# Keys and values of two token tiles from seven block products instead of eight, in a linear-attention and mixture-of-experts kernel

## The chip, the core and the metric

One core of a Trainium2 chip runs one program. TensorE (PE) multiplies matrices, VectorE (DVE) and ScalarE (ACT) work on tiles in SBUF and PSUM, GpSimd (POOL) works on SBUF and issues indirect DMAs, SyncE (SP) issues the other DMAs. The metric is the device time of one execution in microseconds (us), as the median of several runs.

## What is computed

x has 2 x 4096 tokens of 512 numbers, all in float32. The reference, cut to what matters:

```python
xn = layernorm(x)
qkv = relu(einsum('bnc,oc->bno', xn, qkv_weight))        # q, k, v: 32 heads of 16
vk = einsum('bnhe,bnhd->bhed', concat([v, 1]), k)        # per batch and head, over all tokens
att = einsum('bhed,bnhd->bnhe', vk, q); att = att[..., :16] / (att[..., 16:] + 1e-15)
y = att @ proj_weight.T + proj_bias
s = sigmoid(xn @ enc_w + enc_b); cont = s @ s2c_w + s2c_b  # 64 numbers per token
comb = top-2 of softmax(relu(cont @ r_w1 + r_b1) @ r_w2 + r_b2), weights made to sum to 1
moe = sum over the 2 chosen experts of comb * (relu(cont @ e_w1 + e_b1) @ e_w2 + e_b2)
dec = sigmoid(sigmoid(moe @ c2s_w + c2s_b) @ dec_w + dec_b)
out = x + y + layernorm(dec) * ln_g + ln_b
```

## The kernel before

Every float32 operand of a large product is split into a high part (rounded to the type fp32r) and a low part (the rest), and a product is made of three matmuls: high by high, high by low, low by high. ACT writes the high part with a copy or a relu, DVE subtracts it to get the low part.

The program has four stages, one block of code each, with an instruction list per engine that is run in order; semaphores tie the engines together.

- Stage A (`front`): 16 blocks of 512 tokens. Each block of x is normalised, turned by TensorE (four chunks of 128 features, `turn`), split into `xs` (2 x 4 x 512 per partition), multiplied by the encoder weights, and sent through the router. `xs` is stored to a scratch in HBM. The order of one chunk is: TensorE transposes into PSUM (`bT`, two banks), ACT writes the high part (L409), DVE the low part (L602). The first chunk groups of a block's encoder product wait chunk by chunk for the low part (`xl_out`).
- Stage B (`keyvalue`): 64 tiles of 128 tokens, four to a block, in the order `KV_ORDER`. For each tile n, TensorE makes the keys and the values (`key_value`, 12 matmuls of 512 columns each: 4 chunks by 3 passes) into three PSUM banks used in turn (`bK`), ACT writes their relu as the high part (`kh` L967, `v` L971), DVE the low part from the PSUM bank (`kl` L1067, `v` L1073), and TensorE adds the tile's outer products (`outer`, 8 matmuls of 258 columns, L1029 and L1030) to four more banks (`bA`). Beside the tiles, DVE ranks the tokens by expert in the first 14 tiles (`dispatch_dve`), and from tile 13 on GpSimd scatters the tokens' contents to their slots with 128 indirect DMAs (`scatter`, L942): one after a tile's key low part, two after its value low part. Tiles 32 to 40 also carry the closing of the first batch: totals (`totals`), a masked turn (`turn_pe`, `turn_act`, `turn_dve` at tile 34), four products with the projection weight (`project_pe`, `project_act`, `project_dve` at tiles 36 to 39, all through one PSUM bank `bX`), and a spread (`spread_pe` at tile 40). The projection weight is split in tiles 20 to 23 (L997, L1102).
- Stage C (`experts`): 39 groups of 512 slots through their expert.
- Stage D: queries, attention output, decoder, final norm.

In stage B SP loads a block's `xs` as soon as the values of the block two before are made (L920).

## Time and profile before

| | |
|---|---|
| median of 3 runs | 1907.64 us (1907.30 to 1907.71) |
| the profiled execution | 1907.61 us, its span in the profile 1905.9 us |
| TensorE busy | 1869.9 us, 98% of the span |
| VectorE, ScalarE, GpSimd busy | 1073.4, 744.6, 403.2 us (56%, 39%, 21%) |
| mean granted TensorE clock | 0.994 |
| stage A, B, C, D | about 0 to 486, 486 to 902, 902 to 1097, 1097 to 1906 us |

A matmul's record is longer than its share of the engine: it is pipelined, so what counts is the distance from one start to the next. The same holds, less strongly, for DVE and ACT instructions that wait for nothing. Idle time of an engine is given with what released it; an idle engine that is not the bottleneck costs nothing.

### The profile page before, as it was taken

Reading aid. Unit: us, or ns where it says so; the run is one execution under the profiler, and the core shown is the slowest. Engines: PE = TensorE matmul, PEld = TensorE weight load, DVE = VectorE, ACT = ScalarE, POOL = GpSimd, SP = SyncE. Lnnn points to the kernel's source line nnn. Section 1 sums busy time; section 2 is a strip of 40 time slices with the busy share of each in tenths; the row PEclk is TensorE's granted clock in tenths of the full one; section 3 lists DMA queues with packets and bytes.
Section 4 is the critical chain, followed back from the end, with each engine's and each line's share of the span. In section 5 each row is a group of like instructions: output and inputs, shape, how many; then the busy total and the mean of one; then the engine's idle time right before and its main releaser. Section 6 shows DMA issues by size and latency. Waiting matters only on the chain. (4 is left out here: it accounts for less than half of the span.)

```text
span 1905.9 us, 24767 instructions
## 1 busy us (share of the span) xinstructions
PE 1869.9 (98%) x8924; PEld 1551.0 (81%) x8924; DVE 1073.4 (56%) x2006; ACT 744.6 (39%) x1249; POOL 403.2 (21%) x467
## 2 busy tenths in 40 slices
PE   7999999999999999999999999999999999999997
PEld 6888888888788888888788878888888888888886
DVE  6555556554542222222798755666666666666666
ACT  4544455554121222112787623333333333333333
POOL 2000000000004444430110042222322233333331
PEclk9999999999999999999999999999999999999999
DMA  6531332432122222220788532222222222222211
GB/s 228 220 139 69 148 142 107 183 145 92 69 89 86 79 102 103 105 102 20 216 245 264 181 105 72 95 94 93 94 94 94 89 80 84 91 88 90 95 50 67
DMA packets 91368, 219.50 MB, mean 115 GB/s; under 512 B 29984, under 2 KB 41072, under 8 KB 85104
## 3 DMA queue, kind: packets, MB, share of 16 engines
q1 hardware_dynamic: 82976, 209.36, 31.0%
q0 software_dynamic: 8272, 8.57, 1.7%
q8 instruction: 72, 1.18, 0.3%
q14 instruction: 48, 0.39, 0.1%
HBM read 146.84 MB, written 71.05 MB: 114 GB/s over the span
## 5 line engine op out<-in xcount | busy, mean ns | idle before, releaser
L108 PE MATMUL AB_E<-xs,enc_h 128*128 128x512 f32 x512 | 207.2, 405 | 1.1 <-DVE xs L602 1.1
L110 PE MATMUL AB_E<-xs,enc_h 128*128 128x512 f32 x512 | 200.4, 391 | 0.0
L1596 PE MATMUL D_D<-dec_h,rateh 128*128 128x512 f32 x512 | 200.1, 391 | 0.0
L109 PE MATMUL AB_E<-xs,enc_l 128*128 128x512 f32 x512 | 200.1, 391 | 0.0
L1597 PE MATMUL D_D<-dec_l,rateh 128*128 128x512 f32 x512 | 199.8, 390 | 0.0
L1598 PE MATMUL D_D<-dec_h,ratel 128*128 128x512 f32 x512 | 199.3, 389 | 0.0
L614 DVE TENSOR_TENSOR spl<-sp_t,sph 128x512 fp32r<-128x512 f32 x128 | 88.6, 692 | 195.8 <-ACT sph L422 195.8
L418 ACT ACTIVATE sp_t<-AB_E,cols 128x512 f32<-128x512 f32 x128 | 88.2, 689 | 224.4 <-PE AB_E L110 221.6
L942 POOL DMA_INDIRECT slots_scratch<-ctok,idx x128 | 123.4, 964 | 240.2 <-DVE v L1073 120.7
L1439 POOL DMA_INDIRECT ga<-eo_scratch,idx x64 | 66.1, 1032 | 484.9 <-DVE ratel L1702 466.1
L1495 ACT ACTIVATE rate<-D_Y,cols 128x512 f32<-128x512 f32 x128 | 88.1, 688 | 120.7 <-PE D_Y L1577 120.7
L1702 DVE TENSOR_TENSOR ratel<-rate,rateh 128x512 fp32r<-128x512 f32 x128 | 88.0, 687 | 63.6 <-ACT rateh L1503 63.6
L108 PEld LDWEIGHTS AB_E<-xs,enc_h 128*128 128x128 f32 x512 | 96.5, 188 | 22.7 <-DVE xs L602 5.3
L110 PEld LDWEIGHTS AB_E<-xs,enc_h 128*128 128x128 f32 x512 | 96.4, 188 | 21.0
L1598 PEld LDWEIGHTS D_D<-dec_h,ratel 128*128 128x128 f32 x512 | 96.1, 188 | 20.9
L1596 PEld LDWEIGHTS D_D<-dec_h,rateh 128*128 128x128 f32 x512 | 96.1, 188 | 20.9
L1597 PEld LDWEIGHTS D_D<-dec_l,rateh 128*128 128x128 f32 x512 | 96.1, 188 | 20.5
L109 PEld LDWEIGHTS AB_E<-xs,enc_l 128*128 128x128 f32 x512 | 96.7, 189 | 17.6
L1073 DVE SCALAR_TENSOR_TENSOR v<-AB_E,v 128x512 fp32r<-128x512 f32 x43 | 29.7, 692 | 118.7 <-ACT v L971 118.6
L1446 POOL TENSOR_TENSOR xd<-xd,bias 128x512 f32<-128x512 f32 x64 | 82.7, 1294 | 31.1 <-ACT q L1477 17.0
L372 POOL TENSOR_TENSOR ve<-mv,eps 128x4 f32<-128x4 f32 x15 | 3.0, 199 | 382.2 <-DVE mv L589 382.2
L1347 DVE SCALAR_TENSOR_TENSOR hidl<-C_H,hidh 128x512 fp32r<-128x512 f32 x117 | 80.0, 685 | 5.9 <-ACT hidh L1225 1.3
(322 smaller groups left out, 4612.5 us busy)
## 6 DMA issues: line engine op xcount, KB each, us to landing
xs_scratch<-xs SPq DMA_DIRECT2D x16, 2048.0 KB, 8.6
xsd<-xs_scratch SPq DMA_DIRECT2D x15, 2048.0 KB, 7.9
xs<-xs_scratch SPq DMA_DIRECT2D x14, 2048.0 KB, 8.0
wt<-ew_scratch SPq DMA_DIRECT2D x39, 513.0 KB, 3.8
xd<-in_x SPq DMA_DIRECT2D x16, 1024.0 KB, 5.8
out_y<-out SPq DMA_DIRECT2D x64, 256.0 KB, 2.0
x<-in_x SPq DMA_DIRECT2D x15, 1024.0 KB, 5.5
wt<-ew_scratch SPq DMA_DIRECT2D x35, 160.0 KB, 4.2
```

Of the source, the lines that this page charges most:

```text
L108: pe.matmul(out, w_hi, x_hi, start=start, stop=False)
L109: pe.matmul(out, w_lo, x_hi, start=False, stop=False)
L110: return pe.matmul(out, w_hi, x_lo, start=False, stop=stop)
L418: act.activation(T["sp_t"][:, m % 2, :], bE[m % 2][:, :], ACT.Tanh, bias=T["enc_b"][:, m:m + 1], scale=0.5).then_inc(S["sp_out"], 1)
L614: dve.tensor_tensor(T["spl"][:, n % 3, :], T["sp_t"][:, m % 2, :], f32(T["sph"][:, n % 3, :]), ALU.subtract)\
L942: pool.indirect_dma_start(d["slots"][:, :], bass.IndirectOffsetOnAxis(ap=T["idx2" if second else "idx1"][:, t:t + 1], axis=0), T["ctok"][: ...
L1446: pool.tensor_tensor(x[i % 3][:, t, :], x[i % 3][:, t, :], T["bias"][:, :], ALU.add).then_inc(S["xb_out"], 1)
L1495: act.activation(rate[:, k % 2, :], bY[:, :], ACT.Tanh, bias=T["c2s_b"][:, k:k + 1], scale=0.5)\
L1596: pe.matmul(bD[t][:, :], rateh[:, n % 3, o], T["dec_h"][:, k, :], start=(k == 0), stop=False)
L1597: pe.matmul(bD[t][:, :], rateh[:, n % 3, o], T["dec_l"][:, k, :], start=False, stop=False)
L1598: m = pe.matmul(bD[t][:, :], ratel[:, n % 3, o], T["dec_h"][:, k, :], start=False, stop=(k == HC - 1))
L1702: dve.tensor_tensor(ratel[:, n % 3, :], rate[:, k % 2, :], f32(rateh[:, n % 3, :]), ALU.subtract)\
```

## The change

Two tiles of one block (an even tile n and the odd tile n+1, a pair q = n/2) are seen as the two block rows of a matrix A, with the features 0 to 255 and 256 to 511 as its two block columns: A11, A12 for the even tile, A21, A22 for the odd one. The right side has the key weight (B11 over B21) and the value weight (B12 over B22). The eight block products of 256 features are replaced by seven (the Winograd form):

- input sums, written by GpSimd in place into a float32 copy `xf` of the pair's turned x (128 x 4 x 256): S3 = A11 - A21, S1 = A21 + A22, S2 = A22 - S3, S4 = A12 - S2, in this order; four `tensor_tensor` of 128 x 2 x 128, each waiting for the one before it (`sums`, L1042 to L1048 of the new kernel). ACT writes each sum's high part and DVE its low part (`high`, `low`, 128 x 256 each) into `ss`.
- weight sums ta, tb, tc, td (128 x 2 x 512 each), made once by DVE in tiles 4 and 5 and split in tiles 6 to 10.
- products, each 6 matmuls of 512 columns (`product`), in this order on TensorE: M1, M6, M7, M5, M2, M3, M4, through the same three PSUM banks in turn. The outer products of the two tiles of the pair before stand behind M6 and behind M7.
- output sums on DVE (`combine`, 128 x 512, one operand in PSUM and one in SBUF) in four float32 tiles `part`: U2 = M1 + M6, U3 = U2 + M7, V_ODD = U3 + M5, U4 = U2 + M5, K_EVEN = M1 + M2, V_EVEN = U4 + M3, K_ODD = U3 - M4. M1 is copied out of PSUM by ACT. A bank comes free with the last sum that reads it.
- the keys' and values' high and low parts are then made from `part` in SBUF, where they were made from PSUM.

Only tiles 16 to 59 are done in pairs (q = 8 to 29); tiles 0 to 15 and 60 to 63 stay single. GpSimd issues two scatters behind each of U3, K_EVEN and K_ODD of a pair, and makes the sums of pair q+1 ahead of the scatters of pair q. To have x in float32 without the split, stage A also lets ACT copy each chunk of the turned x to `xt` (one more 128 x 512 ACTIVATE per chunk, for the 11 blocks that are used in pairs), DVE's low part waits for that copy too, and SP stores `xt` (1 MB) per block; stage B loads half of that back per pair (512 KB). What ran beside tiles 2q and 2q+1 now runs in a row behind M4 of pair q. `KV_ORDER` ends with block 0 instead of beginning its last half with it. The two casts that fill `cl` move from the start of stage B to tile 61. The first loads of stage C wait for the last pair. Semaphores are shared where they were separate.

The core of the diff:

```diff
+PAIR0, PAIR1 = 16, 60
+                if i in IN_PAIRS:                       # stage A, ACT: after the high part
+                    act.activation(T[f"xt{k % 2}"][:, c, :], bT[c % 2][:, :], ACT.Copy).then_inc(S["xt_out"], 1)
...
+                if i in IN_PAIRS:                       # stage A, DVE: ahead of the low part
+                    dve.wait_ge(S["xt_out"], IN_PAIRS.index(i) * KC + c + 1)
...
+def product(pe, T, S, bank, left, right):
+    for c in range(2):
+        (lh, ll), (rh, rl) = left(c), right(c)
+        pe.matmul(bank[:, :], lh, rh, start=(c == 0), stop=False)
+        pe.matmul(bank[:, :], lh, rl, start=False, stop=False)
+        k = pe.matmul(bank[:, :], ll, rh, start=False, stop=(c == 1))
+    k.then_inc(S["mul_done"], 1)
...
+            for q in range(Q0, Q1):                      # GpSimd
+                if q + 1 < Q1:
+                    sums(q + 1)
+                for u in (U3, K_EVEN, K_ODD):
+                    pool.wait_ge(S["post_out"], sum_done(q, u))
+                    scatter(2)
...
+            def pair(q):                                 # ACT
+                act.wait_ge(S["mul_done"], product_done(q, M1))
+                act.activation(part[0][:, :], pair_bank(q, M1)[:, :], ACT.Copy).then_inc(S["m1_out"], 1)
+                high(q + 1, S2)        # after M6
+                high(q + 1, S3)        # after M7
+                value(n + 1, part[3][:, :])              # after V_ODD
+                high(q + 1, S1)        # after M5
+                key(n, part[0][:, :]); value(n, part[1][:, :])
+                high(q + 1, S4)        # after M3
+                key(n + 1, part[2][:, :])
...
+                multiply(M1, tile(0, 0), weight("wk", 0))      # TensorE
+                multiply(M6, summed(S2), weight("tc"), S2)
+                outer(2 * q - 2)
+                multiply(M7, summed(S3), weight("tb"), S3)
+                outer(2 * q - 1)
+                multiply(M5, summed(S1), weight("ta"), S1)
+                multiply(M2, tile(0, 1), weight("wk", 1))
+                multiply(M3, summed(S4), weight("wv", 1), S4)
+                multiply(M4, tile(1, 1), weight("td"))
+                beside(2 * q)
+                beside(2 * q + 1)
```

How the instructions stand on GpSimd, in the scatters of stage B (`xf` is the pair's float32 x). Before:

```order
L942 DMA slots_scratch<-ctok,idx_62 19968x64
L942 DMA slots_scratch<-ctok,idx_63 19968x64
L942 DMA slots_scratch<-ctok,idx_62 19968x64
L942 DMA slots_scratch<-ctok,idx_63 19968x64
L942 DMA slots_scratch<-ctok,idx_62 19968x64
L942 DMA slots_scratch<-ctok,idx_63 19968x64
```

After, from the last scatter of one pair to the end of the next pair:

```order
L1030 DMA slots_scratch<-ctok,idx_62 19968x64
L1042 TENSOR_TENSOR xf_146<-xf_146 128x2x128
L1044 TENSOR_TENSOR xf_146<-xf_146 128x2x128
L1046 TENSOR_TENSOR xf_146<-xf_146 128x2x128
L1048 TENSOR_TENSOR xf_146<-xf_146 128x2x128
L1030 DMA slots_scratch<-ctok,idx_63 19968x64
L1030 DMA slots_scratch<-ctok,idx_62 19968x64
L1030 DMA slots_scratch<-ctok,idx_63 19968x64
L1030 DMA slots_scratch<-ctok,idx_62 19968x64
L1030 DMA slots_scratch<-ctok,idx_63 19968x64
L1030 DMA slots_scratch<-ctok,idx_62 19968x64
```

Four sums have come to stand between every six scatters.

On DVE, the same stretch of stage B (two tiles) held four instructions. Before:

```order
L1067 SCALAR_TENSOR_TENSOR kl<-AB_E,kh 128x512
L1073 SCALAR_TENSOR_TENSOR v<-B_KV,v 128x4x128
L1067 SCALAR_TENSOR_TENSOR kl<-AB_E,kh 128x512
L1073 SCALAR_TENSOR_TENSOR v<-AB_E,v 128x4x128
```

After, from U3 of one pair to the S4 low part that opens the next (`x2` is two in a row: S2 and S3 of the coming pair):

```order
L1351 TENSOR_TENSOR part_143<-part_142,AB_E 128x512
L1312 TENSOR_TENSOR ss<-xf_145,ss 128x256 x2
L1351 TENSOR_TENSOR part_144<-part_143,AB_E 128x512
L1351 TENSOR_TENSOR part_142<-part_142,AB_E 128x512
L1312 TENSOR_TENSOR ss<-xf_145,ss 128x256
L1351 TENSOR_TENSOR part_141<-part_141,B_KV 128x512
L1305 SCALAR_TENSOR_TENSOR v<-part_144,v 128x4x128
L1351 TENSOR_TENSOR part_142<-part_142,AB_E 128x512
L1300 SCALAR_TENSOR_TENSOR kl<-part_141,kh 128x512
L1351 TENSOR_TENSOR part_143<-part_143,AB_E 128x512
L1305 SCALAR_TENSOR_TENSOR v<-part_142,v 128x4x128
L1300 SCALAR_TENSOR_TENSOR kl<-part_143,kh 128x512
```

The low parts of S2, S3 and S1 of the coming pair now stand ahead of V_ODD, and ahead of K_EVEN, of the present one.

On TensorE, the products with the projection weight of tiles 36 and 37 (`B_X` is the single bank `bX`). Before, the next one follows 24 matmuls of keys and values and 8 outer products later:

```order
L1030 MATMUL B_A<-v,kl 128x258
L108 MATMUL B_X<-wp_h,vth 128x512
L109 MATMUL B_X<-wp_h,vtl 128x512
L110 MATMUL B_X<-wp_l,vth 128x512
L272 MATMUL AB_E<-wv_h,xs_87 128x512
```

After:

```order
L936 MATMUL AB_E<-td_h,xs_87 128x512
L111 MATMUL B_X<-wp_h,vth 128x512
L112 MATMUL B_X<-wp_h,vtl 128x512
L113 MATMUL B_X<-wp_l,vth 128x512
L111 MATMUL B_X<-wp_h,vth 128x512
L112 MATMUL B_X<-wp_h,vtl 128x512
L113 MATMUL B_X<-wp_l,vth 128x512
L934 MATMUL AB_E<-wk_h,xs_87 128x512
```

The two stand back to back behind M4, and the second still waits for DVE's low part of the first; the same holds for tiles 38 and 39.

## Rows read from the trace of the kernel before

**Rows 1.** Busy time by stretch, stage B: stretch, length, PE, PEld, DVE, ACT, POOL, clock, DMA.

```profile
486.00:900.00 414.00, 411.56 (x2034) 349.39 (x2035) 118.43 (x188) 83.98 (x145) 125.08 (x133) 0.99 0.24 87
```

**Rows 2.** Timeline, DVE, keys of tiles 16 and 60: start, length, engine, instruction, idle before.

```profile
592.32 0.69 DVE L1067 SCALAR_TENSOR_TENSOR kl<-B_KV,kh 128x512 fp32r<-128x512 f32 x1 [2.03 <-ACT kh L967]
...
878.43 0.69 DVE L1067 SCALAR_TENSOR_TENSOR kl<-AB_E,kh 128x512 fp32r<-128x512 f32 x1 [2.03 <-ACT kh L967]
```

**Rows 3.** Timeline, TensorE, late stage B: a key matmul and two outer matmuls.

```profile
890.22 0.39 PE L274 MATMUL AB_E<-wk_h,xs 128*128 128x512 f32 x1
890.44 0.28 PE L1029 MATMUL B_A<-v,kh 128*128 128x258 f32 x1
890.56 0.28 PE L1030 MATMUL B_A<-v,kl 128*128 128x258 f32 x1
```

**Rows 4.** Instruction groups of GpSimd: instruction, count, busy us, mean ns, idle before.

```profile
L942 POOL DMA_INDIRECT slots_scratch<-ctok,idx x128 | 123.4, 964 | 240.2 <-DVE v L1073 120.7 <-DVE kl L1067 91.4 <-issue 28.0
L1446 POOL TENSOR_TENSOR xd<-xd,bias 128x512 f32<-128x512 f32 x64 | 82.7, 1294 | 31.1 <-ACT q L1477 17.0 <-DVE mo L1657 7.6 <-issue 5.1
```

**Rows 5.** Timeline, DVE and GpSimd at tile 20 of stage B.

```profile
621.70 0.69 DVE L1073 SCALAR_TENSOR_TENSOR v<-B_KV,v 128x512 fp32r<-128x512 f32 x1 [3.01 <-ACT v L971]
622.31 0.68 DVE L1102 TENSOR_TENSOR wp_l<-wp_raw,wp_h 128x512 fp32r<-128x512 f32 x1
622.67 1.15 POOL L942 DMA_INDIRECT slots_scratch<-ctok,idx  x1 [2.75 <-DVE v L1073]
624.12 0.96 POOL L942 DMA_INDIRECT slots_scratch<-ctok,idx  x1 [0.30 <-issue]
```

**Rows 6.** Timeline, GpSimd in stage D: an indirect DMA, then two dependent `tensor_tensor`.

```profile
1533.55 0.95 POOL L1439 DMA_INDIRECT gb<-eo_scratch,idx  x1 [0.30 <-issue]
1534.51 0.21 POOL L1421 TENSOR_TENSOR ve<-mv,eps 128x4 f32<-128x4 f32 x1
1534.80 1.04 POOL L1423 TENSOR_TENSOR rs<-ve,half_down 128x4 f32<-128x4 f32 x1
```

**Rows 7.** Groups of DVE and ACT: 128x256 from SBUF, and 128x512 from SBUF.

```profile
L733 DVE TENSOR_TENSOR es<-e_raw,es 128x256 fp32r<-128x256 f32 x8 | 3.4, 420 | 0.0
L473 ACT ACTIVATE es<-e_raw 128x256 fp32r<-128x256 f32 x8 | 3.2, 401 | 0.0
L1503 ACT ACTIVATE rateh<-rate 128x512 fp32r<-128x512 f32 x128 | 81.0, 633 | 4.1
```

**Rows 8.** Timeline, ACT, tile 36: two independent activations from PSUM.

```profile
724.93 0.60 ACT L971 ACTIVATE v<-AB_E 128x512 fp32r<-128x512 f32 x1 [3.78 <-PE AB_E L274]
725.42 0.60 ACT L788 ACTIVATE mh<-B_X 128x512 fp32r<-128x512 f32 x1
```

**Rows 9.** Timeline, start of a block in stage A, its fourth chunk.

```profile
131.23 0.58 ACT L409 ACTIVATE xs<-A_T 128x512 fp32r<-128x512 f32 x1
...
131.97 0.68 DVE L602 TENSOR_TENSOR xs<-A_T,xs 128x512 fp32r<-128x512 f32 x1
132.06 0.40 PE L108 MATMUL AB_E<-xs,enc_h 128*128 128x512 f32 x1
...
132.75 0.44 PE L108 MATMUL AB_E<-xs,enc_h 128*128 128x512 f32 x1
```

**Rows 10.** Timeline, start of stage B, DVE and TensorE; start of stage D, TensorE.

```profile
487.23 0.90 DVE L1085 CAST cl<-ones 64x512 fp32r<-64x512 f32 x2
...
493.02 0.36 PE L1029 MATMUL B_A<-v,kh 128*128 128x258 f32 x1 [1.86 <-DVE v L1073]
...
1098.24 0.47 PE L118 MATMUL D_X<-wq_h,xsd 128*128 128x512 f32 x1 [1.64 <-PEq L1115]
```

**Rows 11.** Busy time by stretch, after two gaps on TensorE (columns as in rows 1).

```profile
494.00:496.00 2.00, 2.00 (x7) 1.61 (x7) 1.90 (x4) 0.00 (x0) 0.00 (x0) 0.53 0.00 0
496.00:498.00 2.00, 2.00 (x7) 1.52 (x7) 0.24 (x1) 0.00 (x0) 0.00 (x0) 0.62 0.00 0
...
1099.00:1101.00 2.00, 2.00 (x10) 1.50 (x8) 1.90 (x4) 0.00 (x0) 1.20 (x2) 1.00 0.83 179
```

More of the change, by code:

```diff
@@ L168, in place @@
         put("A", f"x{i}", [P, NT, DIM])
+    for i in range(2):
+        put("A", f"xt{i}", [P, KC, BLK])
     put("A", "sp_t", [P, 2, BLK])
@@ new lines, in totals @@
+            def totals(k):
+                act.wait_ge(S["outer_done"], HALF * (k + 1))
+                wait(act, S["ks_done"], k)
+                for g in range(KC):
+                    act.activation(total[:, g, :], bA[g][:, 0:VW], ACT.Copy).then_inc(S["total_out"], 1)
+            for n in range(PAIR0):
+                single(n)
+            for s in range(4):
+                high(Q0, s)
+            for q in range(Q0, Q1):
+                pair(q)
+            for n in range(PAIR1, TT):
+                single(n)
@@ L1097, in _, with beside @@
+            def beside(n):
                 if n == X_TURN:
@@ L1105, in _, with combine, pair @@
                     project_dve(dve, T, S, 1, 0, n - X_M, bX)
+            def combine(q, u, m, out, other, op=ALU.add, after=None):
+                dve.wait_ge(S["mul_done"], product_done(q, m))
+                if after is not None:
+                    dve.wait_ge(S["post_out"], sum_done(q, after))
+                a, b = part[other][:, :], pair_bank(q, m)[:, :]
+                dve.tensor_tensor(part[out][:, :], a, b, op).then_inc(S["post_out"], 1)
+            def pair(q):
+                n = 2 * q
+                if q > Q0:
+                    key(n - 1, part[2][:, :])
+                    low(q, S4)
+                dve.wait_ge(S["m1_out"], q - Q0 + 1)
+                dve.wait_ge(S["vl_out"], n)
+                dve.wait_ge(S["kl_out"], n)
+                combine(q, U2, M6, 1, 0)
+                combine(q, U3, M7, 2, 1, after=U2)
+                if q + 1 < Q1:
+                    low(q + 1, S2)
+                    low(q + 1, S3)
+                combine(q, V_ODD, M5, 3, 2, after=U3)
+                combine(q, U4, M5, 1, 1)
+                if q + 1 < Q1:
+                    low(q + 1, S1)
+                combine(q, K_EVEN, M2, 0, 0)
+                value(n + 1, part[3][:, :], n)
+                combine(q, V_EVEN, M3, 1, 1, after=U4)
+                key(n, part[0][:, :])
+                combine(q, K_ODD, M4, 2, 2, op=ALU.subtract)
+                value(n, part[1][:, :], n + 1)
+                if n == CLOSE_AT:
+                    dve.wait_ge(S["b_consts"], 5)
+                    close_products(dve, T, S, 0)
+                beside(n)
+                beside(n + 1)
@@ new lines, in _ @@
+            dve.memset(T["dent"][:, :, :], 1.0).then_inc(S["prepared"], 1)
+            dve.wait_ge(S["prepared"], 12)
+            for i in range(2):
+                k = dve.tensor_copy(v[:, i, :, 2 * P:VW], T["dent"][:, :, 0:2])
+            k.then_inc(S["prepared"], 1)
+            dve.tensor_copy(T["tri"][:, :], T["trif"][:, :]).then_inc(S["tri_out"], 1)
+            dispatch = dispatch_dve(dve, T, S)
+            for n in range(PAIR0):
+                key(n, bank(n, 0)[:, :])
+                if n < RANK_AT or X_CNT < n:
+                    next(dispatch, None)
+                    next(dispatch, None)
+                value(n, bank(n, 1)[:, :], n)
+                weight_sums(n)
@@ new lines, in _ @@
+            for s in range(4):
+                low(Q0, s)
+            for q in range(Q0, Q1):
+                pair(q)
+            key(PAIR1 - 1, part[2][:, :])
+            for n in range(PAIR1, TT):
+                if n == PAIR1 + 1:
+                    dve.wait_ge(S["mul_done"], product_done(Q1 - 1, M4))
+                    for i in range(2):
+                        dve.tensor_copy(T["cl"][MOE:P, i, :], f32(T["ones"][MOE:P, 0:1]).broadcast_to([MOE, BLK]))\
+                            .then_inc(S["cl_ones"], 1)
+                key(n, bank(n, 0)[:, :])
+                value(n, bank(n, 1)[:, :], n)
```

396 lines of the change are left out of this document (271 added, 125 removed).

## The prediction

> **What bounds the kernel now.** I read the busy time by stretch first. In stage B TensorE is busy for 411.6 of 414 us, DVE for 118, ACT for 84, GpSimd for 125 [rows 1]; the page gives TensorE 98% of the whole span. So stage B is a row of matmuls without holes, and each matmul taken out of it is worth its distance from start to start. The timeline of TensorE gives 0.12 us for an outer matmul of 258 columns and 0.22 to 0.23 for one of 512 [rows 3, 9]. The keys of tiles 16 and 60 start at 592.32 and 878.43 [rows 2]: 286.1 us for the 44 tiles that the change turns into 22 pairs. Of that, 3.5 us are the products and turns of the first batch that stand among them (12 matmuls of 512 columns, 2.7 us, and two groups of four turns), so a tile takes 282.6 / 44 = 6.42 us, and (6.42 - 8 x 0.119) / 24 = 0.228 us is the price of a matmul; I use 0.227.
>
> **What TensorE saves.** A pair has 7 x 6 = 42 matmuls where two tiles had 48; the 16 outer matmuls stay. 42 x 0.227 + 16 x 0.119 = 11.43 us against 12.84. If nothing else waits, the 22 pairs take 22 x 11.43 + 3.5 = 255.0 us, 31.1 less than before.
>
> **What the pair asks of the other engines.** Prices first. DVE: 128x512 is 0.69 long, and an independent instruction follows 0.61 after it (621.70 to 622.31) [rows 5]; 128x256 is 0.42 [rows 7], its distance taken as half of 0.61 and a little, 0.33. ACT: 0.60 from PSUM with the next 0.49 later [rows 8], 0.63 from SBUF, 0.40 for 128x256 [rows 7]. DVE in a pair: 7 output sums and 4 low parts of 128x512, 4 of 128x256: 11 x 0.61 + 4 x 0.33 = 8.0 us of 11.43, which fits. ACT: 0.49 + 4 x 0.52 + 4 x 0.29 = 3.7, which fits. GpSimd: an indirect DMA is 0.96 long and the next starts 0.30 after its end [rows 4, 5]. A sum of 128x256 isn't in the trace; 128x512 is 1.294 [rows 4] and 128x4 is 0.21 [rows 6], and the straight line between them gives 0.74 for 256 (proportion alone, the lower bound, 0.65; 0.85, the line plus half of the 0.21 for the two-part operands, the upper). A dependent one starts 0.08 after the one before [rows 6]. Six scatters and four sums: 6 x 1.27 + 4 x 0.82 = 10.9 us of 11.43. GpSimd is nearly full, so its place in the cycle decides.
>
> **The cycle.** GpSimd makes the sums of pair q+1 only behind the scatters of pair q-1, and these wait for K_EVEN and K_ODD of pair q-1. Behind the sums wait ACT's high part and DVE's low part of S2 and S3, and these stand on DVE ahead of V_ODD, U4 and K_EVEN of pair q. From K_EVEN's end to the next K_EVEN's end:
> GpSimd's entry 0.28 (low part ends 622.39, scatter 622.67) [rows 5]; four scatters, the first 1.15, the others 0.96, three gaps of 0.31: 4.96; together 5.24. The first is 1.15 since DVE is in the value's low part then, an instruction with both inputs in SBUF, which now follows K_EVEN: at tile 20 the scatter that begins 0.32 before the end of such an instruction takes 1.15, the next 0.96 [rows 5].
> Gap 0.05 (DMA ends 1534.50, next starts 1534.51 [rows 6]), sums 4 x 0.74 + 3 x 0.08: 3.25.
> High part of S3 0.44, its low part 0.37 until V_ODD may start.
> V_ODD 0.69; ACT: value's high part 0.56, S1's high part 0.40; DVE: S1's low part 0.37, K_EVEN 0.69: 2.71.
> Sum 12.01 us. That is 0.58 more than TensorE needs, so TensorE waits, mainly ahead of M4, whose bank is held until U4. The cycle has slack to use up in the first three pairs, and the scatters end with the 20th pair (9 are sent before, 6 go with each pair, 128 in all), after which GpSimd has time. After the stalls told of next four pairs run at TensorE's pace. That leaves 12 pairs with the excess: 12 x 0.58 = 7.0 us. Three pairs (10, 11, 16) have two more DVE instructions at their end: 0.5 each, 1.5. The first M6 waits for the low part of its sum, which ACT and DVE can only make after tile 15: 0.5.
>
> **The round trip through one bank.** In the order of the new kernel two products with the projection weight stand next to each other behind M4 of pairs 18 and 19, and the second waits for the first one's high and low part. In the trace a whole tile lies between. In pair 18 DVE still has a queue: by the cycle above K_ODD ends 2.4 us after TensorE has issued M4, then come ACT's high part of the key (0.52) and of the product (0.60), DVE's low part (0.69) and three handovers (0.12): 4.4, of which the first product fills 0.7, so TensorE waits 3.7 us. In pair 19 the queue is nearly gone: 2.5 us. Together 6.2. After 1.86 us without work at 493.02 the granted clock was 0.53 and 0.62 over the 4 us from 494 on, (0.47 + 0.38) x 2 = 1.7 us lost, while after the 1.64 us at 1098.24 it stayed at 1.00 [rows 10, 11]. A wait of 2.5 us or more lies beyond the first, so I take two falls to 1.2 GHz at 1.6 us: 3.2.
> The 22 pairs: 255.0 + 7.0 + 1.5 + 0.5 + 6.2 + 3.2 = 273.4 us, against 286.1: 12.7 us less.
>
> **Stage A.** At a block's start the fourth chunk is just in time: its low part ends 131.97 + 0.68 = 132.65, the matmul that needs it starts 132.75, which is 3 x 0.23 after 132.06 [rows 9]. Now DVE waits for `xt` as well: ACT begins it 0.49 after 131.23, it ends 132.32, the low part starts 132.36 where it was 131.97, so TensorE waits 0.38. Eleven blocks: 4.2 us more. All other chunks have whole encoder groups of 12 matmuls (2.7 us) between them, and the copy's 0.5 us on ACT falls into these. The `xt` stores and `xf` loads (1 MB a block, 0.5 MB a pair) go to DMA engines that are busy for 24% in stage B [rows 1]; the xf load has a whole pair's time, I cost it at nothing.
> **Start of B.** The `cl` casts (0.90) stood on DVE ahead of the low part for which TensorE waited 1.86 us at 493.02 [rows 10]: 0.9 less. The weight sums (four of 128x1024) fall in DVE's idle time of tiles 4 to 10: nothing; without that cover they would cost up to 1 us.
> Sum: -12.7 + 4.2 - 0.9 = -9.4. The profiled execution took 1907.61 us, 1.7 around its span and 0.03 under the median: **1898.2 us**.
>
> **A rule weighed.** The scatter of 1.15 us beside a DVE instruction with two SBUF inputs [rows 5] is the one row here in which the two engines meet. The Trainium skill, page "SBUF — State Buffer", section "Who interferes with whom", says that such an instruction and a GpSimd one that reads SBUF exclude each other for their whole length. The trace agrees for the scatter. It speaks against this change, which gives DVE eight such instructions a pair; in my cycle only S2's low part falls into a sum, and the rule adds under 0.1 us.
>
> **Rivals.**
> 1. GpSimd isn't what binds (its sum nearer 0.65 or the gaps shorter): pairs at TensorE's 11.43, stalls 2.5 each. 255.0 + 0.5 + 5.0 + 3.2 = 263.7, 9.7 less than the forecast has; 1888.5 us. For it: the excess is only 0.58 of 12. Against: four terms of the cycle are read, one is drawn.
> 2. The slow side: the GpSimd-DVE exclusion. If each of the four scatters meets a two-input DVE instruction (0.19 each in place of one) and each sum waits 0.15, the cycle is 13.2, with 17 pairs bound: 17 x 1.77 = 30 in place of 7, 1898.2 + 23 = 1921. The change gives nothing from a cycle of about 12.4 on (17 x 0.97 = 16.5 = 7 + 9.4). For it: after K_EVEN DVE runs low parts without a hole. Taken at a cycle of 12.7 (17 x 1.27 = 21.6, 14.6 more): 1913.
> 3. TensorE's waits of 0.6 us a pair bring the lower clock each time: 1.6 in each of 22 pairs, less the 0.6 that the cycle holds anyway: 1920. Against: the clock stayed at 1.00 after 1.64 us [rows 10, 11].
> That the matmuls aren't fewer is excluded: the instruction order shows 132 less.
>
> **How the numbers follow.** Forecast 0.50 (1892 to 1905, from the sum's 0.65 to 0.85: the cycle moves by -0.4 to +0.4, 5 us over 12 pairs), rival 1 0.21, rival 2 0.22, rival 3 0.03, something unseen 0.04. A measurement of this kernel tells about 0.2% (3.8 us) from no change. Of the forecast 0.42 lie below 1903.8 and 0.08 within; rival 1 is all faster; rival 2 is split 0.08 within and 0.14 slower. Faster 0.64, within 0.2% 0.17, slower 0.19. The range leaves out half of rival 1's tail and the far half of rival 2: 1887 to 1913.
>
> **What would show it.** Each step: M1 to M1 in pairs 11 to 16 about 12.0 us (11.4: rival 1; 12.6 and more: rival 2) with TensorE's wait before M4 on U4; GpSimd's sums at 0.74 each (0.65 or 0.85 would move the cycle by 0.4) and its scatters at 1.15 then 0.96; two waits of 2 to 4 us on the projection's low part with the clock at 0.5 after them; 0.4 us at the start of eleven blocks of stage A with `xt` as what is waited for; the first outer product 0.9 earlier. Wrong would be: waits on DMA of `xf`, or a stage C that changes.

## The result, and the profile after

The changed kernel takes 1903.68 us in the median (1901.89 to 1905.04) where the kernel before takes 1907.64 in the same series: ratio 0.998, 95% interval 0.9973 to 0.9987. It is faster by 4.0 us; the forecast was 9.4 faster. The time lies inside the range, and the direction is right, but less than half of the forecast gain is there. The profiled execution took 1903.88 us with a span of 1902.1, 3.8 shorter than the span before.

The first view is the head of the page of the kernel after, with the busy time of each engine.

```profile
span 1902.1 us, 25374 instructions
...
PE 1854.7 (98%) x8792; PEld 1525.1 (80%) x8792; DVE 1215.4 (64%) x2256; ACT 815.1 (43%) x1407; POOL 473.8 (25%) x555
```

TensorE has 132 matmuls less. At 0.227 us each they are worth 30 us, and the span is only 3.8 us shorter. So about 26 us of what was taken from TensorE came back as waits, late starts and a lower clock. (Its busy time, whose ends are modelled, fell by 15.2 us only and hides part of this.) Where they are is read from four marks that both traces have: the last router product of stage A, the low part of the key of tile 15, that of tile 60, and the first turn of stage C. Here are the first two in the kernel before, then the first three in the kernel after; tile 60 before is in [rows 2]:

```profile
485.13 0.61 PE L533 MATMUL A_L<-r,rhh 128*128 128x16 f32 x4 [1.52 <-DVE rhh L630]
...
585.90 0.69 DVE L1067 SCALAR_TENSOR_TENSOR kl<-AB_E,kh 128x512 fp32r<-128x512 f32 x1 [2.03 <-ACT kh L967]
```

```profile
490.69 0.61 PE L556 MATMUL A_L<-r,rhh 128*128 128x16 f32 x4 [1.53 <-DVE rhh L655]
...
588.85 0.69 DVE L1300 SCALAR_TENSOR_TENSOR kl<-AB_E,kh 128x512 fp32r<-128x512 f32 x1 [2.03 <-issue]
...
874.08 0.69 DVE L1300 SCALAR_TENSOR_TENSOR kl<-AB_E,kh 128x512 fp32r<-128x512 f32 x1 [2.28 <-ACT kh L1108]
```

The four marks on TensorE and DVE, and the end:

| mark | before | after | difference | forecast for the stretch | measured for it |
|---|---|---|---|---|---|
| last router product of stage A | 485.13 | 490.69 | +5.56 | +4.2 | +5.6 |
| key of tile 15 | 585.90 | 588.85 | +2.95 | -0.9 | -2.6 |
| key of tile 60 | 878.43 | 874.08 | -4.35 | -12.7 | -7.3 |
| first turn of stage C | 904.45 | 900.34 | -4.11 | 0 | +0.2 |
| end | 1905.9 | 1902.1 | -3.8 | 0 | +0.3 |

The pairs are 5.4 us short of the forecast, stage A costs 1.4 more, the start of stage B gives 1.7 more, the rest costs 0.5. The sum of these, 5.6, is the miss.

About 1.0 us of stage A's 5.56 need not come from the change. The first router product is 1.04 us later than before (66.22 for 65.18), and a second profile of the kernel before (experiment 6) has it at 66.43. The ten longer blocks behind it make the other 4.5.

The pairs themselves, by the busy time in stretches from the first matmul of M1 to the next one (pairs 14, 15, 18, 19 and 26):

```profile
664.45:676.45 12.00, 11.98 (x60) 9.55 (x59) 8.42 (x16) 4.38 (x10) 8.93 (x10) 1.00 0.66 235
676.45:688.61 12.16, 12.07 (x59) 9.59 (x59) 8.59 (x16) 4.55 (x10) 8.92 (x10) 1.00 0.19 61
...
713.63:730.91 17.28, 13.55 (x67) 10.80 (x66) 12.38 (x22) 7.24 (x15) 13.21 (x14) 1.00 0.48 170
730.91:748.02 17.11, 14.73 (x65) 11.99 (x64) 10.38 (x17) 5.65 (x11) 9.31 (x11) 0.90 0.30 95
...
820.67:833.99 13.32, 12.12 (x60) 9.55 (x59) 8.44 (x16) 4.38 (x10) 8.74 (x10) 1.00 0.60 213
```

The columns are the stretch, its length, busy time of PE, PEld, DVE, ACT and POOL, the granted clock, and the DMA share and GB/s. The reader should look at the second number first: it is 12.00 and 12.16 in turn in the bound pairs, as forecast (12.01); 11.59 and 11.48 in pairs 21 and 22, behind the two long waits. Note that PE reads as busy for 11.98 of 12.00 us in a bound pair: ends of matmuls are modelled, and the 0.5 us is spread over four places, 0.09 to 0.18 each in pair 14 (behind the first matmul of M1, at the first outer product, behind it, and behind the first matmul of M4; up to 0.25 in pair 15). The busy time doesn't show it; the distance from M1 to M1 does.

The round that sets 12.00 is seen in the timeline of GpSimd for pair 16, to be put beside the sum in the prediction:

```profile
688.74 1.15 POOL L1030 DMA_INDIRECT slots_scratch<-ctok,idx  x1 [1.53 <-DVE part L1351]
...
692.73 0.96 POOL L1030 DMA_INDIRECT slots_scratch<-ctok,idx  x1 [0.30 <-issue]
693.72 0.75 POOL L1042 TENSOR_TENSOR xf<-xf 128x256 f32<-128x256 f32 x1
...
696.17 0.73 POOL L1048 TENSOR_TENSOR xf<-xf 128x256 f32<-128x256 f32 x1
```

K_EVEN of pair 15 is at 687.78 on DVE and ends at 688.46:

```profile
687.78 0.68 DVE L1351 TENSOR_TENSOR part<-part,AB_E 128x512 f32<-128x512 f32 x1
```

The first scatter starts 0.28 later and takes 1.15, the next ones 0.96 with gaps of 0.30; the sums take 0.73 to 0.75, drawn at 0.74. On DVE the round closes with V_ODD and U4 in one row, S1's low part and the next K_EVEN (the low part of S3 stands just ahead of these, at 697.45):

```profile
697.79 1.28 DVE L1351 TENSOR_TENSOR part<-part,AB_E 128x512 f32<-128x512 f32 x2
699.53 0.43 DVE L1312 TENSOR_TENSOR ss<-xf,ss 128x256 fp32r<-128x256 f32 x1 [0.47 <-issue]
699.88 0.68 DVE L1351 TENSOR_TENSOR part<-part,B_KV 128x512 f32<-128x512 f32 x1
```

From K_EVEN at 687.78 to K_EVEN at 699.88 it is 12.10 us.

What TensorE waited for in the pairs, by the list of waits (total, times, longest):

```profile
PE B_X L111 <- DVE ml L821: 5.8, 2, 3.4
PE B_KV L934 <- DVE part L1351: 2.0, 3, 1.2
PE AB_E L934 <- DVE part L1351: 0.7, 2, 0.3
PE AB_E L934 <- DVE ss L1312: 0.5, 1, 0.5
```

The two waits on `ml` are the round trips (forecast 3.7 and 2.5, measured 3.4 and 2.4), and the granted clock behind them, in stretches of 2 us, falls twice, as forecast:

```profile
730.00:732.00 2.00, 1.89 (x6) 1.54 (x7) 0.31 (x2) 0.60 (x1) 1.86 (x3) 0.76 0.09 33
732.00:734.00 2.00, 2.00 (x6) 1.55 (x5) 2.00 (x3) 0.41 (x1) 1.84 (x3) 0.50 0.00 0
734.00:736.00 2.00, 2.00 (x12) 1.74 (x12) 0.46 (x2) 0.60 (x2) 0.60 (x1) 0.89 0.29 75
748.00:750.00 2.00, 2.00 (x6) 1.58 (x5) 1.15 (x2) 0.60 (x1) 1.82 (x4) 0.53 0.93 395
750.00:752.00 2.00, 2.00 (x7) 1.54 (x6) 1.12 (x2) 0.60 (x1) 1.63 (x2) 0.62 0.57 226
```

0.50 is the lower level, 1.2 GHz. The loss is (0.24 + 0.50 + 0.11) x 2 = 1.7 us and (0.47 + 0.38) x 2 = 1.7 us.

Stage A, where a block's fourth chunk is due (the second block of pairs, timeline of all engines; to be put beside [rows 9]):

```profile
133.66 0.59 ACT L432 ACTIVATE xt<-A_T 128x512 f32<-128x512 f32 x1
...
134.35 0.69 DVE L627 TENSOR_TENSOR xs<-A_T,xs 128x512 fp32r<-128x512 f32 x1 [0.35 <-ACT xt L432]
134.47 0.40 PE L113 MATMUL AB_E<-xs,enc_h 128*128 128x512 f32 x1
...
135.09 0.50 PE L111 MATMUL AB_E<-xs,enc_h 128*128 128x512 f32 x1 [0.22 <-DVE xs L627]
```

DVE waits for `xt` and TensorE for DVE: 134.47 to 135.09 is 0.62 where a matmul takes 0.23. The blocks of 28.89 us have become 29.34 to 29.39 in ten places, 0.45 each.

### The profile page after: what moved, and what is told of

It reads as the page before. It is cut to its first block and busy times, and to the rows that moved or that the text cites. A ratio compares the mean times of both kernels' runs of the same rounds, so it can differ in the third digit from the quotient of the medians.

```text
span 1902.1 us, 25374 instructions
## 1 busy us (share of the span) xinstructions
PE 1854.7 (98%) x8792; PEld 1525.1 (80%) x8792; DVE 1215.4 (64%) x2256; ACT 815.1 (43%) x1407; POOL 473.8 (25%) x555
## 5 line engine op out<-in xcount | busy, mean ns | idle before, releaser
L1030 POOL DMA_INDIRECT slots_scratch<-ctok,idx x128 | 129.2, 1009 | 158.5 <-DVE kl L1300 83.9
L1806 ACT ACTIVATE rateh<-rate 128x512 fp32r<-128x512 f32 x128 | 81.0, 633 | 4.1
```

Of the source, the lines that this page charges most:

```text
L1030: pool.indirect_dma_start(d["slots"][:, :], bass.IndirectOffsetOnAxis(ap=T["idx2" if second else "idx1"][:, t:t + 1], axis=0), T["ctok"][: ...
```

## The experiments

All ratios are to the kernel before. "The changed kernel" is the one with pairs. Where a kernel is compared with it in us, the two medians (its own is 1903.68) are from different series, and the intervals of the ratios reach 1 to 3 us to either side. So a difference below about 4 us rests on the traces and not on the times.

### 1. No scatters in the pairs

```diff
                 if q + 1 < Q1:
                     sums(q + 1)
-                for u in (U3, K_EVEN, K_ODD):
-                    pool.wait_ge(S["post_out"], sum_done(q, u))
-                    scatter(2)
-            for n in range(PAIR1, TT):
-                beside(n)
...
```

The 119 scatters of the pairs and behind them are left out altogether, and the waits for their landing are lowered to match; the slots are not filled, so this kernel only measures time.

> The changed kernel without the 119 indirect DMAs (scatters) that GpSimd sends in the pairs and after them (they are left out altogether, 9 of 128 remain). Theory A, GpSimd is what holds the pairs at 12.0 us (K_EVEN, four scatters, four sums, S3, V_ODD, K_EVEN): without them GpSimd's sums come as soon as their data does, and 14 pairs fall from 12.0 to 11.5, the one of 13.32 too: 14 x 0.5 + 1.8 = 8.8 us less than the changed kernel, 1895. The stalls in the two pairs with two products each stay. Theory B, DVE's and ACT's own chain or TensorE's small waits on kl hold the pairs: M1 to M1 stays 12.0, and only the 1.3 of the pair of 13.32 could go: 1902 to 1904.

Measured: 1890.31 us (1889.08 to 1890.89), ratio 0.9909 (0.9892 to 0.9925), 13.4 less than the changed kernel. Pair 12 of it (the columns as above):

```profile
637.93:649.41 11.48, 11.48 (x59) 9.80 (x58) 9.49 (x18) 5.41 (x11) 2.67 (x4) 1.00 0.63 228
```

In the changed kernel pairs 11 and 12 took 12.79 and 12.60. Theory A holds: every pair between 10 and 17 is at 11.48 or within 0.4 of it, and so are those from 21 on, 26 included. Theory B (DVE's or ACT's chain alone) is out, since their instructions are the same. The gain was larger than I expected (13.4 against 8.8), because the scatters cost more than the plain excess. From M1 of pair 8 to M1 of pair 29 the changed kernel takes 266.3 us and this one 254.1: 12.2. By pairs, 0.4 to 0.7 in ten of them, but 1.31, 1.12 and 1.17 in pairs 11, 12 and 17 (those with extra DVE instructions at the end), 1.30 in pair 18 and 1.84 in pair 26. In pair 18 half of it is the wait for `ml`, 3.39 us in the changed kernel and 2.73 here. That pairs 11 and 12 are at 11.48 here shows that two more DVE instructions cost TensorE nothing by themselves. In the changed kernel they lengthen a scatter. This is the fourth scatter of the round in pair 11, beside a row of DVE instructions with both inputs in SBUF: the two on `wp_l`, then the low part of the key (changed kernel, GpSimd and DVE):

```profile
631.06 1.49 POOL L1030 DMA_INDIRECT slots_scratch<-ctok,idx  x1 [0.30 <-issue]
```

```profile
630.42 1.30 DVE L1340 TENSOR_TENSOR wp_l<-wp_raw,wp_h 128x512 fp32r<-128x512 f32 x2 [0.62 <-ACT wp_h L1099]
```

It takes 1.49 us for 0.96, and the round from K_EVEN (626.12) to K_EVEN (638.83) takes 12.71. The rounds of pairs 12, 17 and 18 hold such a scatter too (1.48, 1.43, 1.45). (This run alone can't tell the place of the scatters from their mere number. The next two can.)

### 2. One scatter more behind K_EVEN

```diff
-                for u in (U3, K_EVEN, K_ODD):
+                for u, count in ((U3, 1), (K_EVEN, 3), (K_ODD, 2)):
                     pool.wait_ge(S["post_out"], sum_done(q, u))
-                    scatter(2)
+                    scatter(count)
```

> The changed kernel with the six scatters of a pair placed 1, 3, 2 behind U3, K_EVEN, K_ODD in place of 2, 2, 2: GpSimd's work is the same, but one scatter more (0.96 + 0.30) stands between K_EVEN and the next sums. Theory A (the loop K_EVEN, scatters, sums, S3, V_ODD, K_EVEN sets the period): bound pairs take 12.0 + 1.26 = 13.27 us, 16 of them 20 us more, and since the lead won in the two long waits is used up sooner too, 1923 to 1926. Theory B (GpSimd's total of 10.9 a pair, or DVE's, sets it): no change, 1903.7.

Measured: 1925.11 us (1922.16 to 1925.68), ratio 1.0084 (1.0068 to 1.0099). Pair 15 takes 13.45 and pair 16:

```profile
697.62:710.90 13.28, 12.15 (x59) 9.57 (x59) 8.43 (x16) 5.48 (x14) 8.95 (x10) 1.00 0.59 212
```

The same work in the same instructions, moved by one place, makes a pair 1.28 us longer (13.28 for 12.00), which is one scatter with its gap (0.96 + 0.30). The waits of TensorE are now long enough to be listed, and they are ahead of M4, where the prediction put them:

```profile
PE AB_E L934 <- DVE part L1351: 13.1, 11, 1.6
PE B_KV L934 <- DVE part L1351: 6.6, 5, 1.7
```

(In the changed kernel such a wait, ahead of M4, is listed only in pairs 11, 12, 17, 18 and 26, with 0.33 to 1.18 us; in a plain bound pair 0.40 of the 0.52 us has been lost before M4 starts.) Experiment 2 is the direct proof of the round K_EVEN, scatters, sums, S3, V_ODD, K_EVEN. GpSimd's busy time in a pair is 8.95, as in the changed kernel (8.93): neither its load nor DVE's sets the time.

### 3. The same scatters, without waits

```diff
-                for u in (U3, K_EVEN, K_ODD):
-                    pool.wait_ge(S["post_out"], sum_done(q, u))
-                    scatter(2)
+                scatter(6)
```

> The changed kernel with the six scatters of a pair issued right behind the four sums, without waits on DVE's U3, K_EVEN and K_ODD. GpSimd still needs 6 x 1.27 + 4 x 0.82 = 10.9 us a pair. Theory A (the place of the scatters behind K_EVEN closes the cycle): the loop through K_EVEN is gone, GpSimd's 10.9 is under TensorE's 11.5, so the pairs take 11.5 and the kernel about 8 us less than the changed one, 1896. Theory B (GpSimd and DVE exclude each other, each scatter or sum that meets a DVE instruction with two SBUF inputs is longer by 0.2 to 0.3): with about six meetings a pair GpSimd needs 12.1 to 12.7, the pairs stay at 12 or more and the time is the same or worse, 1903 to 1912.

Measured: 1895.83 us (1892.17 to 1896.61), ratio 0.9941 (0.9925 to 0.9958), 7.9 less than the changed kernel. The profiled execution was the fastest of the four, 1892.17, at a mean clock of 0.995; the others have 0.992 and 0.993, and 0.002 of 1890 us is 3.8 us. So what follows holds for an execution with fewer falls of the clock than usual. From M1 of pair 8 to M1 of pair 29 it takes 255.6 us, 10.7 less than the changed kernel. The formerly bound pairs are at 11.48 to 11.66, but for three and those with the round trips. The three are 11, 12 and 17 (12.54, 12.42, 12.71, of which the last one holds four turns), where TensorE waits for the low part of a key:

```profile
PE B_A L1212 <- DVE kl L1298: 2.0, 3, 0.8
```

The long waits for `ml` are still there, 3.29 and 2.50 us. Behind the first one the clock did not fall this time (timeline of TensorE, and the stretch behind it):

```profile
725.62 0.50 PE L111 MATMUL B_X<-wp_h,vth 128*128 128x512 f32 x1 [3.29 <-DVE ml L821]
```

```profile
726.00:728.00 2.00, 2.00 (x10) 1.65 (x9) 0.75 (x2) 0.61 (x2) 1.72 (x2) 1.00 0.00 0
```

At the places of the three longer pairs the sums and DVE's instructions with two inputs in SBUF meet. GpSimd and DVE in pair 11:

```profile
629.47 1.07 POOL L1044 TENSOR_TENSOR xf<-xf 128x256 f32<-128x256 f32 x1
630.62 1.06 POOL L1046 TENSOR_TENSOR xf<-xf 128x256 f32<-128x256 f32 x1
```

```profile
629.87 1.22 DVE L1338 TENSOR_TENSOR wp_l<-wp_raw,wp_h 128x512 fp32r<-128x512 f32 x1
631.01 1.22 DVE L1298 SCALAR_TENSOR_TENSOR kl<-part,kh 128x512 fp32r<-128x512 f32 x1
```

A sum of 0.74 takes 1.06 and a DVE instruction of 0.68 takes 1.22. Both engines go on at one instruction per 1.14 us (629.87 to 631.01, 630.62 to 631.76), where each alone has 0.61 and 0.82. Theory B was right in its mechanism and not in its size: with the scatters unpaced such meetings are more, but GpSimd has room for them in all pairs but those with extra DVE work.

### 4. The projection products apart

```diff
-        X_RANK, X_CNT, X_TURN, X_M, X_KS = RANK_AT, RANK_AT + 1, CLOSE_AT + 2, CLOSE_AT + 4, CLOSE_AT + 8
+        X_RANK, X_CNT, X_TURN, X_M, X_KS = RANK_AT, RANK_AT + 1, CLOSE_AT + 2, CLOSE_AT + 4, CLOSE_AT + 12
+        X_PROJECT = {X_M + 2 * g: g for g in range(KC)}
...
-                if X_M <= n < X_M + KC:
+                if n in X_PROJECT:
```

> The changed kernel with the four projection products of the first batch one to a pair (tiles 36, 38, 40, 42) and the spread at tile 44, so that no two stand next to each other behind M4. Theory A: the two waits on ml (3.40 and 2.38 us) go, and with them the lower clock behind them (0.90 and 0.87 over two pairs, about 3.4 us); the lead that GpSimd won during the waits goes too, which costs two pairs 0.5 each: 5.8 + 3.4 - 1.0 = 8.2 us less than the changed kernel, 1895.5. Theory B, the clock would have fallen there without the waits: 5.8 - 1.0 = 4.8 less, 1899.

Measured: 1895.37 us (1894.12 to 1896.43), ratio 0.9939 (0.9923 to 0.9956), 8.3 less than the changed kernel. The pairs 18 and 19 (pair 20 takes 12.55):

```profile
713.11:726.02 12.91, 12.58 (x65) 10.32 (x63) 9.44 (x18) 5.21 (x11) 9.76 (x11) 1.00 0.62 220
726.02:738.64 12.62, 12.48 (x62) 10.28 (x61) 9.13 (x17) 4.95 (x10) 9.45 (x11) 1.00 0.18 57
```

17.28 and 17.11 have become 12.91 and 12.62, and the granted clock is 1.00 in all pairs: without the two waits there is no fall here. Theory A, with the clock at 3.4 us in its sum, holds; theory B (1899) doesn't.

### 5. The copy behind the low part, in stage A

```diff
                     if c == 0:
                         wait(act, S["xt_stored"], 16 * (k - 1))
+                    act.wait_ge(S["xl_out"], i * KC + c + 1)
...
-                if i in IN_PAIRS:
-                    dve.wait_ge(S["xt_out"], IN_PAIRS.index(i) * KC + c + 1)
```

(TensorE waits for `xt` before it writes that bank again, two chunks later.)

> The changed kernel with ACT's copy to xt behind DVE's low part in stage A instead of ahead of it (DVE no longer waits for xt, ACT waits for the low part, and TensorE waits for xt before it writes that bank again). Theory A, the step of 0.45 us at the start of ten blocks is DVE's wait for xt of the fourth chunk: the step goes, 4.9 us of stage A's 5.6 come back, the time is 1898.8. Theory B, ACT, which now waits 0.7 us for each low part, passes it on to its next tanh and TensorE waits for that: the time is within 1 us of the changed kernel's or above it.

Measured: 1899.87 us (1897.72 to 1901.27), ratio 0.9958 (0.9942 to 0.9975), 3.8 less. Every block of stage A is back at 28.88 to 28.90 us, and stage A's end is 0.84 later than before in place of 5.56. Of that 0.84 nothing grows from block to block. The first router product is 0.25 to 1.24 us later in the profiles of the changed kernel and its variants, and 1.25 us later in the second profile of the kernel before, so it isn't the copy's. ACT in a block start of this kernel:

```profile
133.62 0.60 ACT L433 ACTIVATE xt<-A_T 128x512 f32<-128x512 f32 x1 [0.87 <-DVE xs L628]
134.64 0.69 ACT L442 ACTIVATE sp_t<-AB_E,cols 128x512 f32<-128x512 f32 x1 [0.42 <-PE AB_E L113]
```

ACT stands idle 0.87 us for the low part, and still waits 0.42 for TensorE ahead of its next tanh: the wait costs nothing there. Theory A holds, by the blocks; the times alone (0.9942 to 0.9975 against 0.9973 to 0.9987) hardly part the two kernels.

### 6. The casts alone, in the kernel before

The two casts to `cl` stand at tile 61 and not at the start of stage B; all else is the kernel before. It was run twice, the second time with the kernel before and the changed kernel profiled once more beside it.

```diff
-            for i in range(2):
-                dve.tensor_copy(T["cl"][MOE:P, i, :], f32(T["ones"][MOE:P, 0:1]).broadcast_to([MOE, BLK]))\
-                    .then_inc(S["cl_ones"], 1)
...
+                if n == 61:
+                    for i in range(2):
+                        dve.tensor_copy(T["cl"][MOE:P, i, :], f32(T["ones"][MOE:P, 0:1]).broadcast_to([MOE, BLK]))\
+                            .then_inc(S["cl_ones"], 1)
```

> The kernel before with one part of the change alone: the two casts to cl (0.90 us of DVE) stand at tile 61 and not at the start of stage B. Theory A: the first outer product's wait falls from 1.86 to about 1.0 us, and the clock, which fell to 0.53 and 0.62 at 494 to 498 behind the wait of 1.86, stays at 1.00 there as it does in the changed kernel: 0.9 + 1.7 = 2.6 us from the projections of tile 0 to the key of tile 15, 1905.2. Theory B, the clock falls with or without the longer wait: 0.9 alone, 1906.8.

> The kernel before with the casts to cl at tile 61, a second time and in more rounds. Theory A (0.9 for the casts and 1.7 for a fall of the clock at 494 to 498 that comes only behind the longer wait): ratio to the kernel before 0.9986 with an interval that leaves out 1, and again no 2 us below 0.9 after the first outer product. Theory B (0.9 alone, the clock falls in some executions of either kernel): ratio 0.9995, the interval holds 1.

> The kernel before, unchanged, profiled a second time. Theory A: the clock falls twice at the start of stage B, once behind the two gaps of 1.52 and 0.84 and once behind the wait of 1.9 before the first outer product, as in the first profile. Theory B: the second fall is missing this time or has another length.

Measured: 1905.20 us, ratio 0.9992 (0.9982 to 1.0001), and in the second series 1906.11 us, ratio 0.999 (0.9981 to 0.9999). The kernel before against itself gave 1.000 (0.999 to 1.001). By the times alone the casts are worth between nothing and 3.6 us, and no more can be said. The traces say more. From the last router product to the key of tile 15 it is 100.77 and 100.75 us in the two profiles of the kernel before, 98.18 and 98.20 in those with the casts late. That is 2.6 less twice over, and the changed kernel has 98.16 and 98.41 in its two profiles. The clock, first in the second profile of the kernel before, then with the casts late:

```profile
494.00:496.00 2.00, 1.76 (x10) 1.61 (x11) 1.97 (x4) 0.00 (x0) 0.00 (x0) 0.85 0.00 0
496.00:498.00 2.00, 2.00 (x6) 1.59 (x5) 1.39 (x3) 0.00 (x0) 0.00 (x0) 0.50 0.00 0
498.00:500.00 2.00, 2.00 (x8) 1.59 (x8) 0.00 (x0) 0.19 (x1) 0.00 (x0) 0.80 0.00 0
```

```profile
494.00:496.00 2.00, 2.00 (x11) 1.61 (x10) 1.93 (x3) 0.00 (x0) 0.00 (x0) 1.00 0.00 0
496.00:498.00 2.00, 2.00 (x10) 1.66 (x9) 0.52 (x2) 0.60 (x1) 0.00 (x0) 1.00 0.00 0
```

Both kernels have a fall between 486 and 492, behind two gaps of 1.52 and 0.83 us. Behind the wait ahead of the first outer product there is a second one where that wait was 1.86 or 1.87 us, and none where it was 0.98 or 1.11. So in these four profiles the casts cost 0.9 by themselves and 1.7 through the clock.

> The changed kernel, unchanged, profiled a second time. The clock at the start of stage B: one fall (A) or two or a longer one (B). The pair of 13.32 (tiles 52 and 53): if GpSimd's hole of 1.5 us in front of a scatter belongs to the program it is there again, at the same scatter; if it came from outside, it is gone and the pair takes 12.0 to 12.2.

The changed kernel took 1903.18 us (0.9979, 0.9969 to 0.9989). It has again one fall at the start of stage B, longer this time (0.66, 0.50, 0.50 and 0.63 from 490 to 498), and the wait ahead of the first outer product is absorbed by it: 101.28 us to the first M1 against 101.03, nearly the same. So the parts of the 2.6 us differ from profile to profile: this one lost 3.4 us to the clock at the start of stage B where the first one lost 1.7 us and waited 0.90. The pair with tiles 52 and 53 took 13.31, with the hole on GpSimd at the same scatter:

```profile
821.76 0.96 POOL L1030 DMA_INDIRECT slots_scratch<-ctok,idx  x1 [3.02 <-DVE part L1351]
```

So the hole belongs to the program and not to one execution. What it is stays open (below).

### 7. All repairs together

The first kernel has the edits of experiments 3, 4 and 5. The second one also moves the high and low parts of `wp` from tiles 20 to 23 to tiles 11 to 14:

```diff
-                if 20 <= n < 20 + KC:
-                    c = n - 20
+                if 11 <= n < 11 + KC:
+                    c = n - 11
...
```

> The changed kernel with all three repairs: scatters without waits behind the sums, projection products one to a pair, xt copied behind the low part. If the three costs are apart from each other their gains add up: 7.9 (scatters) + 8.3 (products) + 3.8 (copy) by the medians, and the pairs behind the former waits no longer lose a lead (+1.0): 1882.7. If the lead on GpSimd was what e3 or e2 lived on, less than 17 of the 20 come together: 1887 or more.

> As e7, and the high and low parts of wp stand at tiles 11 to 14, in DVE's idle time, and not at tiles 20 to 23. With scatters unpaced pairs 11 and 12 of e2 took 12.54 and 12.42 us with DVE's wp_l at 1.22 us beside sums of 1.06, while without scatters they took 11.48 with the same DVE work. Theory A (the meeting of sums and two-input DVE instructions is what costs): without wp_l there both are 11.5, 2.0 us less than e7. Theory B (GpSimd is late there for another reason): as e7.

Measured: 1881.58 us (1880.46 to 1883.06), ratio 0.9861 (0.9846 to 0.9876), and 1879.30 us (1877.58 to 1880.36), ratio 0.9849 (0.9835 to 0.9862). The gains add up (22.1 of 1903.7, 21 were expected), and moving the `wp` parts gives 2.3 more: pairs 11 and 12 went from 12.46 and 12.44 to 11.48 each. So the meeting of sums and two-input DVE instructions was what cost there. The 2.3 us is within the noise of the two medians; the 1.9 us of the two pairs is not. In the second kernel the waits of TensorE in the pairs are

```profile
PE B_A L1214 <- DVE kl L1300: 0.6, 1, 0.6
PE AB_E L935 <- DVE ss L1312: 0.5, 1, 0.5
PE B_A L1214 <- DVE v L1305: 0.4, 1, 0.4
```

1.5 us in all, where the changed kernel had 9.0. It is 24.4 us faster than the changed kernel and 28.4 faster than the kernel before.

## Why the prediction was right or wrong

**What bounds, and the price of a matmul: right, a little low.** TensorE's rate sets an undisturbed pair: 11.48 us in experiments 1, 3 and 7 against 11.43. Over 22 pairs that is 1.1 us.

**The round through GpSimd: the mechanism and its size right.** 12.01 was forecast, 12.00 and 12.16 in turn were measured, and one more scatter in the round gave 13.28. Each term was within 0.1: entry 0.28, first scatter 1.15 (drawn from the one row at tile 20), sums 0.73 to 0.75 (drawn at 0.74, between bounds of 0.65 and 0.85), and the value for which I had no row was the one that decided between the forecast and rival 1.

Two slips of the working change nothing here: the gap ahead of the sums is put at 0.05 where [rows 6] give 0.01, and 5 us to either side of 1898.2 is 1893 to 1903, not 1892 to 1905.

The place of TensorE's waits was right only where the round is longer than usual. The prediction had them "mainly ahead of M4"; in a plain bound pair they are small and spread, mostly before M4.

**How many pairs it binds: wrong, and the largest part of the miss.** The prediction said "The cycle has slack to use up in the first three pairs" and "After the stalls told of next four pairs run at TensorE's pace. That leaves 12 pairs with the excess". Experiment 1 tells which pairs the scatters lengthen: 10 to 18 and 23 to 28, fifteen. Pairs 8 and 9 and 19 to 22 take the same time with and without them (within 0.2 us). So the slack held for two pairs at the entry and not for three, and behind the second stall, which lies in pair 19, for three (20, 21, 22) and not for four. At the entry GpSimd had no lead to give: the scatters of tile 15 wait for its value, so the sums for pair 9 come at the end of pair 8. Pair 9 takes 11.88 and, without scatters, 11.94; that is the entry's cost and not the round's. In all the scatters cost 12.2 us by experiment 1, where the sum had 7.0 for the excess and 1.5 for extra DVE work, 8.5. The 3.7 between them:

- fifteen pairs at 0.53 in place of twelve at 0.58: 0.9 more;
- 0.16 to 0.19 more in pairs 13, 15, 25 and 27: 0.7;
- the pairs with extra DVE work: (1.31 + 1.12 + 1.17) - 3 x 0.53 = 2.0 in place of 1.5, 0.5 more. The size was nearly right, and the reason wasn't given: it is a scatter of 1.43 to 1.49 us beside instructions with both inputs in SBUF;
- 0.8 in pair 18 and 1.3 in pair 26 (the one of 13.32), which no step had;
- 0.5 less in pairs 8, 9, 23 and 28.

**Entry and round trips: right, for the first pair.** 0.5 forecast and measured for the first M6; 3.7 and 2.5 forecast, 3.4 and 2.4 measured. The two clock falls were taken at 1.6 each and measured 1.7 each, and experiment 4 shows that they hang on the waits: without them there was no fall and 8.3 us came back. That a long wait always brings a fall of 1.7 us isn't so: one of 3.29 us brought none in experiment 3, and in the profiles of experiments 2 and 5 the first of the two brought one that cost twice as much, 3.4 us. That both falls came as forecast is in part luck.

**Stage A: right in its place, nearly right in size.** 0.38 was forecast for eleven blocks, 4.2 in all. 0.45 was measured in ten, 4.5, with the eleventh hidden in what the first block varies by. The other 1.0 of the 5.56 lies within that variation, which the kernel before shows as well; what makes it is open. The step left out that the matmul behind a late one is late too (0.34 from 135.09 to the next one, where 0.23 is usual). Experiment 5 took all of it back. I had read `xt` on ACT only as a delay of the low part and did not ask who else could be made to wait; ACT had 0.87 us to spare.

**The start of stage B: the term was mis-sized.** 0.9 was forecast and 2.6 came. [Rows 10, 11] showed both the wait of 1.86 us and the clock at 0.53 and 0.62 behind it, and I priced round trips with this very pair of rows. I did not apply it to the wait that the change makes shorter. Experiment 6 shows both parts in two profiles each way.

**Rivals.** Rival 1 (GpSimd doesn't bind, 1888.5) is out by the 12.00. Rival 2 (exclusion) was forecast at a round of 12.7 and is out for the plain pairs by the same number. Its meetings exist. In the changed kernel they add 0.2 to the first scatter of a round, which the forecast had, and 0.5 to the third or fourth in pairs 11, 12, 17 and 18. At 731 to 734, behind a round trip, a sum takes 1.06, and in experiment 3 three pairs are 0.9 to 1.1 us longer than in experiment 1. The Trainium skill, page "SBUF — State Buffer", section "SBUF: two separate sides", has the two engines exclude each other for the whole length of an instruction. The rows differ in part: if neither could start before the other's record ended, one of each would take 0.68 + 0.74 = 1.42 us and they take 1.14, so something overlaps; the measured 1.14 is what to count with. The same goes for the scatter of [rows 5], for which the prediction says that the trace agrees: it began 0.32 before the end of DVE's instruction and took 0.19 longer, not 0.32. Rival 3 (a clock fall in each pair) is out: the granted clock is 1.00 in all pairs but 19 and 20. It is so even in experiment 2, with waits of 1.1 to 1.7 us in most pairs; there it falls behind the two long waits alone (pairs 18 to 20).

**The sum again, with what was measured:** pairs -7.3 (forecast -12.7; 3.7 of it GpSimd's round, 1.1 the price of a matmul, about 0.5 a second late pair at the entry), stage A +5.6 (+4.2; 4.5 of it by the blocks), start of B -2.6 (-0.9), the end of B and what follows +0.5 (0; the first wait of stage C is 2.30 where it was 2.00). Together -3.8.

## What to carry to other kernels

When work is given to an idle engine, don't count only its busy time; write down the round of waits that passes through it, term by term, and ask which queued instruction has no need to be in it: here six indirect DMAs with waits that no data asked for held fifteen of 22 pairs back by 0.4 us or more, and taking the waits away gave twice what the whole change had given. For a forecast, count with no lead for an engine that works one step ahead unless the trace shows the lead when the loop begins. And where a wait is made shorter or longer, price what the clock may do behind it with the same rows in both directions, and give that price a range: the same wait brought none, one or two falls' worth of time in these traces. A mark in one profile is no better than its spread over several, as the first block of stage A shows.
